# The last run's normalised rows turned on VectorE and through DRAM, ahead of two activations, in place of eight TensorE transposes

## The chip, the cores and the metric

One core of one Trainium2 chip runs the whole kernel. The metric is the time of one execution on the device in microseconds (us). Six actors matter. TensorE does the matrix products (PE in the profile, its weight loads are PEld). VectorE (DVE), ScalarE (ACT) and GpSimd (POOL) do the elementwise work. SyncE (SP) only issues DMA transfers and waits for the semaphores that guard them, and 16 DMA engines move the bytes. SBUF is the on-chip memory of 128 partitions, PSUM the memory into which TensorE writes.

## The reference

What is computed is a conditioned transformer block on x of shape (8, 256, 256): 8 batch rows, 256 tokens, 256 features, all float32. Cut to what matters:

```python
emb = jnp.dot(silu(t), ada_w) + ada_b
shift_msa, scale_msa, gate_msa, shift_mlp, scale_mlp, gate_mlp = jnp.split(emb, 6, axis=-1)
norm = _ln(x) * (1.0 + scale_msa[:, None]) + shift_msa[:, None]
h = gelu_exact(jnp.dot(norm, ssm_w1) + ssm_b1)                 # 256 -> 256
x = x + gate_msa[:, None] * (jnp.dot(h, ssm_w2) + ssm_b2)      # 256 -> 256
norm2 = _ln(x) * (1.0 + scale_mlp[:, None]) + shift_mlp[:, None]
hf = gelu_tanh(jnp.dot(norm2, ff_w1) + ff_b1)                  # 256 -> 512
x = x + gate_mlp[:, None] * (jnp.dot(hf, ff_w2) + ff_b2)       # 512 -> 256
```

Here `_ln` subtracts the mean of a row and multiplies with the reciprocal root of its variance.

## The kernel before, in words

The 8 batch rows are taken two at a time: a **group** is 512 tokens, held as four **tiles** of 128 tokens (one token on each partition) by 256 features. Tile t belongs to half hb = t // 2 of its group, one batch row. There are 8 **runs**: runs 0 to 3 are the first layer (hidden width 256) on groups 0 to 3, runs 4 to 7 the second layer (hidden width 512) on the same groups. `LAST` is run 7. Each run goes through these steps, and each step is a small function on its engine:

1. `ln_stats` (VectorE) and `ln_scales` (GpSimd): mean and reciprocal root of each token. GpSimd's last product of a run is `mean_rstd`.
2. `normalise` (ScalarE, line 298): xhat, four activations of 128x256, one for each tile.
3. `transpose_xhat` (TensorE, line 697): xhat has a token on each partition, and the product wants a feature on each partition. Eight transposes of 128x128 (two for each tile) against an identity matrix write `ps_tr` in PSUM.
4. `split_norm` (ScalarE, line 308, then VectorE, line 428): the turned xhat times its scale column, split into a rounded part `norm_hi` and the rest `norm_lo`, four instructions of 128x256 on each engine. The split is what makes three products in a reduced format add up to a float32 one.
5. `up(i, m)` (TensorE, lines 709, 710, 714): six products of 128x512 for each of the run's chunks m (128 hidden columns each), four of them with `norm_hi`, then two with `norm_lo`. `up(i, 0)` waits for all of `norm_hi` and, after the four, for all of `norm_lo`. A bank of PSUM must be free too: `up(i, m)` waits for `h_lo` of the chunk four places earlier.
6. `gelu` (ScalarE, line 318), `split_h` (ScalarE, line 325, then VectorE, line 436): the hidden values, split into `h_hi` and `h_lo`.
7. `down(i, hb)` (TensorE, lines 747 to 749): in a second-layer run 24 products of 128x256 for each half. The hidden values are the weights that TensorE loads here: 128 neighbouring columns of `h_hi` or `h_lo` make one tile. In the last run `down_tile` does the same 48 products tile by tile into `ps_last`.
8. `apply_gate` (VectorE, line 446), `add_bias` and `add_branch` (GpSimd, lines 634 and 641), and the store of the finished half (SyncE, line 276, for runs 4 to 6; line 282, tile by tile, for run 7).

The order of the work is written out by hand, one list for each engine; each engine takes its list in order, and semaphores tie the lists together. Around the change TensorE's list says up(6, 0), up(6, 1), down(5, 0), transpose_xhat(7), up(6, 2), up(6, 3), down(5, 1), the four up(7, m), down(6, 0), down(6, 1), and then the last run's 48 products. ScalarE's says split_norm(6), hidden_pair(5, 2) (gelu and split_h of chunks 2 and 3), normalise(7), hidden_pair(6, 0), split_norm(7), hidden_pair(6, 2). VectorE's says split_norm(6), split_h(5, 2), split_h(5, 3), apply_gate(4, 1), split_h(6, 0), split_h(6, 1), apply_gate(5, 0), split_norm(7), split_h(6, 2) and (6, 3), apply_gate(5, 1). SyncE, after all loads, has only the stores: of each half of runs 4, 5 and 6 as soon as GpSimd has added its branch (`residual_done`), then the four tiles of run 7.

Of the kernel before, what the change touches and what calls it, by code (L numbers as in the profile page):

```python
# [6 lines left out]
ACT = mybir.ActivationFunctionType  # L7
F32 = mybir.dt.float32
F32R = mybir.dt.float32r

P = 128
EPS = 1e-6
HALVES = 2


def conditioned_block_kernel(
# [8 lines left out]
    ff_w1: bass.AP,  # L25
    ff_w2: bass.AP,
    gate_scratch: bass.AP,
    out: bass.AP,
):
    B, S, D = x.shape  # L30
    KD = D // P
    CT = S // P
    NG = B // HALVES
    TILES = HALVES * CT
# [12 lines left out]

    BY_HALVES = 2

    SLOT = 32  # L50
    SLOTS = P // SLOT
    SIDE_BY_SIDE = ((0, GATE), (1, GATE), (1, SCALE), (1, SHIFT))

    with ExitStack() as ctx:
        def sb(name, shape, dt=F32):
            return ctx.enter_context(nc.sbuf_tensor(name, shape, dt))
# [102 lines left out]
        mean_rstd_done = sem("mean_rstd_done")  # L159
        xhat_ready = [sem(f"xhat_ready{i}") for i in range(RUNS)]  # L160
        transposed = sem("transposed")
        norm_hi_ready = sem("norm_hi_ready")
        norm_lo_ready = sem("norm_lo_ready")
        up_done = sem("up_done")
# [32 lines left out]
        def half_count(i, hb):  # L197

            return HALVES * i + hb + 1
# [5 lines left out]
        def norm_count(i, hb):  # L205

            return KD * half_count(i, hb)

        def tile_span(hb):
            return slice(CT * hb, CT * (hb + 1))  # L210

        def cols_of(hb):
            return slice(HT * hb, HT * (hb + 1))

        block = ctx.enter_context(nc.Block())

        @block.sync
        def _(sp):
            def load_ada(n, s):
                sp.dma_start(ada_sb[:, n, s], ada_w[:, n, s]).then_inc(ada_loaded[n][s], 16)  # L220

            def load_x(b):
                g, hb = b // HALVES, b % HALVES
                sp.dma_start(xres[:, g, tile_span(hb), :].rearrange("p c f -> p (c f)"),  # L224
                             x[b].rearrange("(p c) f -> p (c f)", c=CT)).then_inc(x_loaded[b], 16)

            def load_w(dst, w, signal):
# [44 lines left out]
            for i in range(NG, LAST):  # L272
                for hb in range(HALVES):
                    b = HALVES * group_of(i) + hb
                    sp.wait_ge(residual_done, half_count(i, hb))
                    sp.dma_start(out[b].rearrange("(p c) f -> p (c f)", c=CT),
                                 xres[:, group_of(i), tile_span(hb), :].rearrange("p c f -> p (c f)")
                                 ).then_inc(out_stored, 16)
            for t in range(TILES):
                hb, c = t // CT, t % CT  # L280
                sp.wait_ge(last_residual, t + 1)
                sp.dma_start(out[HALVES * (NG - 1) + hb].rearrange("(p c) f -> p c f", c=CT)[:, c, :],
                             xres[:, NG - 1, t, :]).then_inc(out_stored, 16)
            sp.wait_ge(out_stored, 16 * (HALVES * (NG - 1) + TILES))

        @block.scalar
        def _(act):
# [14 lines left out]
            def split_norm(i):  # L302
                if i > 1:
                    act.wait_ge(up_done, chunk(i - 2, M[layer_of(i - 2)] - 1))
                for hb in range(HALVES):
                    act.wait_ge(transposed, half_count(i, hb))
                    for k in range(KD):
                        act.activation(norm_hi[:, i % 2, k, cols_of(hb)], ps_tr[hb][:, k, :], ACT.Identity,  # L308
                                       scale=scale[:, k, half_count(i, hb) - 1:half_count(i, hb)]
                                       ).then_inc(norm_hi_ready, 1)  # L310

            def gelu(i, m):
# [72 lines left out]

            hidden_pair(5, 0)
            split_norm(6)
            hidden_pair(5, 2)
            normalise(7)

            hidden_pair(6, 0)
            split_norm(7)
# [6 lines left out]
        def _(dve):  # L399
# [25 lines left out]
            def split_norm(i, hb):  # L425
                dve.wait_ge(norm_hi_ready, norm_count(i, hb))
                for k in range(KD):
                    dve.scalar_tensor_tensor(  # L428
                        norm_lo[:, i % 2, k, cols_of(hb)], ps_tr[hb][:, k, :],
                        scale[:, k, half_count(i, hb) - 1:half_count(i, hb)],  # L430
                        norm_hi[:, i % 2, k, cols_of(hb)].bitcast(F32),
                        ALU.mult, ALU.subtract).then_inc(norm_lo_ready, 1)

            def split_h(i, m):
# [254 lines left out]
        def _(pe):  # L689
# [50 lines left out]
                                  start=False, stop=False)  # L740

            def down_tile(i, t, dst):
                n, rows = layer_of(i), slice(P * t, P * (t + 1))
                for m in range(M[n]):
                    if t % CT == 0:
                        pe.wait_ge(h_lo_ready, chunk(i, m))
                    pe.matmul(dst, h_hi[:, i % 2, m, rows], w_down_hi[n][:, m, :], start=(m == 0), stop=False)  # L747
                    pe.matmul(dst, h_hi[:, i % 2, m, rows], w_down_lo[n][:, m, :], start=False, stop=False)  # L748
                    mm = pe.matmul(dst, h_lo[:, i % 2, m, rows], w_down_hi[n][:, m, :],  # L749
                                   start=False, stop=(m == M[n] - 1))  # L750
                return mm

# [189 lines left out]
```

## Time and profile before

| what | us |
|---|---|
| median of the 3 runs shown | 96.97 |
| lowest and highest of them | 95.36 and 97.26 |
| the profiled execution's own time | 94.87 |
| its span (first to last instruction that the profile shows) | 92.7 |

The profiled execution is one more execution. 94.87 less 92.7, that is 2.17 us, lie around its span. All times of day in the rows ("66.17") are us from the start of the span. In a row of the timeline the first number is when an instruction (or a series of the same instruction) starts, the second how long it took; in square brackets stands how long the engine was idle before it, and what ended that. In the chain of waits a matmul counts from when the one before it ends, so its times stand some 0.15 us behind those of the timeline.

### The profile page before, as it was taken

What the parts mean: (1) busy time and instruction counts of PE and PEld (TensorE: products, weight loads), DVE (VectorE), ACT (ScalarE), POOL (GpSimd) and SP (SyncE); (2) the same over time, 40 slices, a digit from 0 to 9 for tenths busy, and PEclk for the clock granted to TensorE, in tenths of its full rate; (3) what the DMA queues carried; (4) which work ended last, traced back from release to release, by engine and by line L of the source; (5) the groups of instructions that cost most, each with busy time, mean ns of one, the idle gap of its engine ahead of it and who ended that gap; (6) DMA issues with size and microseconds to landing.
All of it is one profiled execution on the core that took longest, in us unless ns stands there. A gap on an engine that the chain in (4) does not pass through costs nothing.

```text
span 92.7 us, 1747 instructions
## 1 busy us (share of the span) xinstructions
PE 86.7 (94%) x584; PEld 75.9 (82%) x584; DVE 58.6 (63%) x161; ACT 63.4 (68%) x142; POOL 60.1 (65%) x74
## 2 busy tenths in 40 slices
PE   5999999989999999689999999999999999999960
PEld 3788795679889689469898998989989888999950
DVE  1489988593967973995895779630772505524660
ACT  2666888995997899918999997977387079500000
POOL 3056866487965899979989949999850294053100
PEclk9999999999999999999999999999999999999997
DMA  1999997249999900000000000030212020003422
GB/s 18 362 361 393 400 318 224 72 105 290 415 399 422 394 18 7 0 0 4 0 0 0 7 0 0 0 113 0 113 42 78 0 111 2 0 0 113 166 95 78
DMA packets 5565, 11.87 MB, mean 128 GB/s; under 512 B 742, under 2 KB 1446, under 8 KB 5558
## 3 DMA queue, kind: packets, MB, share of 16 engines
q1 hardware_dynamic: 5270, 11.50, 34.9%
q10 hardware_dynamic: 288, 0.28, 0.9%
q8 instruction: 4, 0.07, 0.3%
q14 instruction: 3, 0.02, 0.1%
HBM read 9.65 MB, written 2.13 MB: 127 GB/s over the span
## 4 chain that ended last, share of the span: by engine, by line
PE 57%; DMA 10%; DVE 9%; SPq 8%; POOL 6%; issue 6%; ACT 1%; POOLq 0%; ACTq 0%
DMA w_up<-in_ff_w_dram 10%; PE ps_down L747 8%; PE ps_up L714 8%; PE ps_down L748 8%; PE ps_down L749 8%; PE ps_up L710 7%; PE ps_up L709 7%; POOL xres L641 4%; PE ps_tr L697 3%; DVE norm_lo L428 3%; SPq L224 3%; SPq L220 2%; DVE stats L408 2%; DVE h_lo L436 1%; SPq L231 1%
## 5 line engine op out<-in xcount | busy, mean ns | idle before, releaser
L641 POOL TENSOR_TENSOR xres<-xres,branch 128x512 f32<-128x512 f32 x14 | 18.0, 1301 | 12.3 <-DVE branch L446 12.3
L747 PE MATMUL ps_down<-w_down_hi,h_hi 128*128 128x256 f32 x80 | 23.0, 288 | 0.4 <-DVE h_lo L436 0.4
L318 ACT ACTIVATE ps_up<-ps_up,up_bias 128x256 f32<-128x256 f32 x48 | 19.3, 464 | 5.6 <-PE ps_up L714 5.6
L436 DVE TENSOR_TENSOR h_lo<-ps_up,h_hi 128x512 fp32r<-128x512 f32 x24 | 15.5, 682 | 12.0 <-ACT h_hi L325 12.0
L748 PE MATMUL ps_down<-w_down_lo,h_hi 128*128 128x256 f32 x80 | 22.6, 283 | 0.0
L749 PE MATMUL ps_down<-w_down_hi,h_lo 128*128 128x256 f32 x80 | 22.6, 283 | 0.0
L634 POOL TENSOR_TENSOR xres<-xres,gate 128x512 f32<-128x512 f32 x16 | 20.4, 1301 | 0.2 <-DMA gate<-gate_scratch 0.2
L709 PE MATMUL ps_up<-norm_hi,w_up_lo 128*128 128x512 f32 x44 | 17.8, 404 | 0.0
L408 DVE BATCH_NORM_STATS2 stats<-xres 128x6 f32<-128x256 f32 x32 | 11.8, 416 | 9.3 <-POOL xres L641 6.5
L710 PE MATMUL ps_up<-norm_hi,w_up_hi 128*128 128x512 f32 x44 | 17.3, 392 | 0.0
L298 ACT ACTIVATE xhat<-xres,mean_rstd,rstd 128x256 f32<-128x256 f32 x28 | 14.8, 621 | 3.2 <-POOL mean_rstd L614 3.1
L747 PEld LDWEIGHTS ps_down<-w_down_hi,h_hi 128*128 128x128 f32 x80 | 15.3, 191 | 1.2 <-issue 0.6
L308 ACT ACTIVATE norm_hi<-ps_tr,scale 128x256 fp32r<-128x256 f32 x32 | 12.9, 495 | 4.8 <-PE ps_tr L697 4.8
L748 PEld LDWEIGHTS ps_down<-w_down_lo,h_hi 128*128 128x128 f32 x80 | 15.3, 191 | 0.3
L749 PEld LDWEIGHTS ps_down<-w_down_hi,h_lo 128*128 128x128 f32 x80 | 15.3, 191 | 0.0
L714 PE MATMUL ps_up<-norm_lo,w_up_hi 128*128 128x512 f32 x44 | 13.9, 396 | 1.4 <-DVE norm_lo L428 1.4
L428 DVE SCALAR_TENSOR_TENSOR norm_lo<-ps_tr,scale,norm_hi 128x256 fp32r<-128x256 f32 x32 | 13.3, 474 | 2.2 <-ACT norm_hi L308 2.2
L325 ACT ACTIVATE h_hi<-ps_up 128x512 fp32r<-128x512 f32 x24 | 13.3, 630 | 0.0
L609 POOL TENSOR_TENSOR rstd<-vareps,minus_half 128x4 f32<-128x4 f32 (+1 forms) x10 | 9.1, 911 | 4.2 <-DVE vareps L415 4.2
L446 DVE TENSOR_TENSOR branch<-ps_down,gate 128x512 f32<-128x512 f32 x14 | 9.5, 682 | 3.3 <-PE ps_down L749 2.5
L714 PEld LDWEIGHTS ps_up<-norm_lo,w_up_hi 128*128 128x128 f32 x44 | 8.0, 188 | 4.1 <-DVE norm_lo L428 2.2
L709 PEld LDWEIGHTS ps_up<-norm_hi,w_up_lo 128*128 128x128 f32 x44 | 8.3, 188 | 2.0 <-ACT norm_hi L308 0.4
(74 smaller groups left out, 105.6 us busy)
## 6 DMA issues: line engine op xcount, KB each, us to landing
gate<-gate_scratch SPq DMA_DIRECT2D x8, 512.0 KB, 7.9
xres<-in_x_dram SPq DMA_DIRECT2D x8, 256.0 KB, 5.3
out_dram<-xres SPq DMA_DIRECT2D x6, 256.0 KB, 2.0
ada_sb<-in_ada_w_dram SPq DMA_DIRECT2D x5, 256.0 KB, 6.0
w_up<-in_ff_w_dram SPq DMA_DIRECT2D x1, 512.0 KB, 9.1
w_down<-in_ff_w_dram SPq DMA_DIRECT2D x1, 512.0 KB, 6.0
out_dram<-xres SPq DMA_DIRECT2D x4, 128.0 KB, 1.7
ada_sb<-in_ada_w_dram ACTq DMA_DIRECT2D x1, 256.0 KB, 4.1
```

The costliest lines, as they stand in the source:

```text
L298: act.activation(xhat[:, i % 2, t, :], xres[:, group_of(i), t, :], ACT.Identity, bias=mean_rstd[:, i, t:t + 1], scale=rstd[:, i, t:t + 1]) ...
L318: act.activation(area, area, (ACT.Gelu, ACT.Gelu_apprx_tanh)[n], bias=up_bias[n][:, m, b:b + 1]).then_inc(gelu_done, 1)
L428: dve.scalar_tensor_tensor(norm_lo[:, i % 2, k, cols_of(hb)], ps_tr[hb][:, k, :], scale[:, k, half_count(i, hb) - 1:half_count(i, hb)], no ...
L436: dve.tensor_tensor(h_lo[:, i % 2, m, :], ps_up[bank(i, m)][:, :], h_hi[:, i % 2, m, :].bitcast(F32), ALU.subtract).then_inc(h_lo_ready, 1)
L634: pool.tensor_tensor(dst, dst, gate[:, row, 1:2, :].to_broadcast([P, CT, D]), ALU.add).then_inc(bias_added, 1)
L641: pool.tensor_tensor(dst, dst, branch[:, i % 2, hb, :, :], ALU.add).then_inc(residual_done, 1)
L709: pe.matmul(dst, w_up_lo[n][:, k, wcols], norm_hi[:, i % 2, k, :], start=(k == 0), stop=False)
L710: pe.matmul(dst, w_up_hi[n][:, k, wcols], norm_hi[:, i % 2, k, :], start=False, stop=False)
L714: mm = pe.matmul(dst, w_up_hi[n][:, k, wcols], norm_lo[:, i % 2, k, :], start=False, stop=(k == KD - 1))
L747: pe.matmul(dst, h_hi[:, i % 2, m, rows], w_down_hi[n][:, m, :], start=(m == 0), stop=False)
L748: pe.matmul(dst, h_hi[:, i % 2, m, rows], w_down_lo[n][:, m, :], start=False, stop=False)
L749: mm = pe.matmul(dst, h_lo[:, i % 2, m, rows], w_down_hi[n][:, m, :], start=False, stop=(m == M[n] - 1))
```

## The change

For run 7 alone (`TURNED = 7`) the eight transposes leave TensorE's list, and the turning is done in another way:

- ScalarE makes xhat of run 7 directly behind split_norm(6), ahead of hidden_pair(5, 2), where before it came behind it.
- VectorE, behind split_norm(6), has four new instructions `transpose` (one for each tile, 128x256): each square of 32 partitions by 32 features is turned in place, into the new tile `squares`. Its elements lie so that the two tiles of a half alternate: the write goes to every second element.
- SyncE, behind the store of run 4's first half, waits for the four, then stores `squares` to DRAM with four DMAs of 32 partitions each (128 KB, in pieces of 512 bytes), waits until they have landed, and loads the result as the new tile `turned` (128 partitions, 512 KB in all, in pieces of 2 KB). The store of run 4's second half, and all later ones, stand behind that.
- split_norm(7), on both engines, reads `turned` in SBUF where it read `ps_tr` in PSUM, and ScalarE's waits for the load.
- The columns of run 7's `norm`, `h_hi` and `h_lo` now lie with the two tiles of a half alternating. So the last run's weight loads take every second column of 256, where before they took 128 neighbouring ones.

The core of the diff:

```diff
+        squares = sb("squares", [P, D // SQ, HALVES, SQ, CT])
+        turned = sb("turned", [P, KD, GT])
...
+        def features_of(i, hb, k):
+
+            if i < TURNED:
+                return ps_tr[hb][:, k, :]
+            return turned[:, k, :].rearrange("q (p e) -> q p e", p=P // SQ)[:, :, CT * SQ * hb:CT * SQ * (hb + 1)]
...
+        def tile_cols(i, t, hidden):
+
+            if i < TURNED:
+                return hidden[:, P * t:P * (t + 1)]
+            return hidden[:, cols_of(t // CT)].rearrange("q (r c) -> q c r", c=CT)[:, t % CT, :]
...
+            def turn(i):
+
+                rows = xhat_scratch[i - TURNED].rearrange("(c q) (p e) -> p q c e", q=SQ, p=P // SQ)
+                sp.wait_ge(squares_ready, TILES * (i - TURNED + 1))
+                for p in range(P // SQ):
+                    sp.dma_start(rows[p], squares[SQ * p:SQ * (p + 1), :, :, :, :].rearrange("q c h j t -> q c (h j t)")
+                                 ).then_inc(squares_stored[i - TURNED], 16)
...
+                sp.wait_ge(squares_stored[i - TURNED], 16 * (P // SQ))
+                sp.dma_start(turned[:, :, :], xhat_scratch[i - TURNED].rearrange("(k q) t -> q k t", q=P)
+                             ).then_inc(turned_loaded[i - TURNED], 16)
...
+            store(4, 0)
+            turn(7)
+            store(4, 1)
...
+                if i >= TURNED:
+                    act.wait_ge(turned_loaded[i - TURNED], 16)
...
+            def turn_squares(i):
...
+                for t in range(TILES):
+                    dve.wait_ge(xhat_ready[i], t + 1)
+                    dve.transpose(squares[:, :, t // CT, :, t % CT], xhat[:, i % 2, t, :].rearrange("p (c j) -> p c j", j=SQ)
+                                  ).then_inc(squares_ready, 1)
...
             split_norm(6, 0)
             split_norm(6, 1)
+            turn_squares(7)
             split_h(5, 2)
...
-                    pe.matmul(dst, h_hi[:, i % 2, m, rows], w_down_hi[n][:, m, :], start=(m == 0), stop=False)
...
+                    pe.matmul(dst, tile_cols(i, t, h_hi[:, i % 2, m, :]), w_down_hi[n][:, m, :], start=(m == 0), stop=False)
...
             down(5, 0)
-            transpose_xhat(7, 0)
-            transpose_xhat(7, 1)
             up(6, 2)
```

Three places show what moves. The first is TensorE's list from the last products of down(5, 0) on (`ps_down`) to the first chunk of run 6 behind it (`ps_up`); before:

```order
L747 MATMUL ps_down<-w_down_hi,h_hi 128x256
L748 MATMUL ps_down<-w_down_lo,h_hi 128x256
L749 MATMUL ps_down<-w_down_hi,h_lo 128x256
L697 MATMUL ps_tr<-ident,xhat 128x128 x8
L709 MATMUL ps_up<-norm_hi,w_up_lo 128x512
L710 MATMUL ps_up<-norm_hi,w_up_hi 128x512
```

The same place of the changed kernel, whose lines have other numbers:

```order
L803 MATMUL ps_down<-w_down_hi,h_hi 128x256
L804 MATMUL ps_down<-w_down_lo,h_hi 128x256
L805 MATMUL ps_down<-w_down_hi,h_lo 128x256
L765 MATMUL ps_up<-norm_hi,w_up_lo 128x512
L766 MATMUL ps_up<-norm_hi,w_up_hi 128x512
```

The eight transposes are gone, and up(6, 2) stands directly behind down(5, 0).

The second is ScalarE's list from split_norm(6) (`norm_hi`) to split_norm(7); between them stand the activations of run 5's chunks 2 and 3 and of run 6's chunks 0 and 1 (`ps_up`, `h_hi`) and xhat of run 7. Before:

```order
L308 ACTIVATE norm_hi<-ps_tr,scale 128x256 x4
L318 ACTIVATE ps_up<-ps_up,up_bias 128x256 x4
L325 ACTIVATE h_hi<-ps_up 128x512 x2
L298 ACTIVATE xhat<-xres,mean_rstd,rstd 128x256 x4
L318 ACTIVATE ps_up<-ps_up,up_bias 128x256 x4
L325 ACTIVATE h_hi<-ps_up 128x512 x2
L308 ACTIVATE norm_hi<-ps_tr,scale 128x256 x4
```

And the same place of the changed kernel:

```order
L355 ACTIVATE norm_hi<-ps_tr,scale 128x256 x4
L342 ACTIVATE xhat<-xres,mean_rstd,rstd 128x256 x4
L365 ACTIVATE ps_up<-ps_up,up_bias 128x256 x4
L372 ACTIVATE h_hi<-ps_up 128x512 x2
L365 ACTIVATE ps_up<-ps_up,up_bias 128x256 x4
L372 ACTIVATE h_hi<-ps_up 128x512 x2
L355 ACTIVATE norm_hi<-turned,scale 128x256 x4
```

The four xhat activations now stand ahead of run 5's six, and the last four read `turned`.

The third is the end of SyncE's queue, from the last loads (of gates and weights) to the end. Before:

```order
L228 DMA w_down<-in_ff_w_dram 128x1024
L241 DMA gate<-gate_scratch 128x1024 [waits gates_stored0] x2
L241 DMA gate<-gate_scratch 128x1024 [waits gates_stored1] x4
L276 DMA out_dram<-xres 128x512 [waits residual_done] x6
L282 DMA out_dram<-xres 128x256 [waits last_residual] x4
```

And the same place of the changed kernel:

```order
L266 DMA gate<-gate_scratch 128x1024 [waits gates_stored1] x4
L313 DMA out_0_dram<-xres 128x512 [waits residual_done]
L302 DMA xhat_scratch<-squares 32x8x128 [waits squares_ready]
L302 DMA xhat_scratch<-squares 32x8x128 x3
L307 DMA turned<-xhat_scratch 128x2x512 [waits squares_stored7]
L313 DMA out_0_dram<-xres 128x512 [waits residual_done] x5
L326 DMA out_0_dram<-xres 128x256 [waits last_residual] x4
```

The four stores and the load of the turned rows stand behind the first store of the output and ahead of the other five.

## Rows read from the trace of the kernel before

**Rows 1.** The page, head and busy time of TensorE

```profile
span 92.7 us, 1747 instructions
PE 86.7 (94%) x584; PEld 75.9 (82%) x584; DVE 58.6 (63%) x161; ACT 63.4 (68%) x142; POOL 60.1 (65%) x74
```

**Rows 2.** The chain of waits that ended last: start, us, what

```profile
66.17 0.87 PE ps_tr L697 x8
67.05 0.23 PE ps_up L709
...
72.69 0.23 PE ps_up L709
...
83.91 0.12 PE ps_tr L747
...
89.55 0.13 PE ps_up L749
```

**Rows 3.** TensorE's timeline, first product of down(5, 0): start, us, what

```profile
63.14 0.28 PE L747 MATMUL ps_down<-w_down_hi,h_hi 128*128 128x256 f32 x1
```

**Rows 4.** ScalarE's timeline from split_norm(6) to split_norm(7)

```profile
54.58 1.70 ACT L308 ACTIVATE norm_hi<-ps_tr,scale 128x256 fp32r<-128x256 f32 x4
...
58.45 1.09 ACT L325 ACTIVATE h_hi<-ps_up 128x512 fp32r<-128x512 f32 x2
59.40 2.09 ACT L298 ACTIVATE xhat<-xres,mean_rstd,rstd 128x256 f32<-128x256 f32 x4
61.98 0.81 ACT L318 ACTIVATE ps_up<-ps_up,up_bias 128x256 f32<-128x256 f32 x2 [0.49 <-PE ps_up L714]
...
66.71 1.57 ACT L308 ACTIVATE norm_hi<-ps_tr,scale 128x256 fp32r<-128x256 f32 x4 [1.55 <-PE ps_tr L697]
```

**Rows 5.** GpSimd's timeline: the last scale of run 7, run 4's first half

```profile
56.61 0.20 POOL L614 TENSOR_TENSOR mean_rstd<-neg_mean,rstd 128x4 f32<-128x4 f32 x1
...
59.26 1.31 POOL L641 TENSOR_TENSOR xres<-xres,branch 128x512 f32<-128x512 f32 x1
```

**Rows 6.** VectorE's timeline in the same stretch

```profile
56.52 1.65 DVE L428 SCALAR_TENSOR_TENSOR norm_lo<-ps_tr,scale,norm_hi 128x256 fp32r<-128x256 f32 x4
59.09 1.29 DVE L436 TENSOR_TENSOR h_lo<-ps_up,h_hi 128x512 fp32r<-128x512 f32 x2 [0.92 <-ACT h_hi L325]
...
64.70 1.29 DVE L436 TENSOR_TENSOR h_lo<-ps_up,h_hi 128x512 fp32r<-128x512 f32 x2 [3.35 <-ACT h_hi L325]
...
67.58 1.66 DVE L428 SCALAR_TENSOR_TENSOR norm_lo<-ps_tr,scale,norm_hi 128x256 fp32r<-128x256 f32 x4 [0.62 <-ACT norm_hi L308]
```

**Rows 7.** Groups by line and shape: count, busy us, mean ns of one

```profile
L298 ACT ACTIVATE xhat<-xres,mean_rstd,rstd 128x256 f32<-128x256 f32 x28 | 14.8, 621 | 3.2 <-POOL mean_rstd L614 3.1
L308 ACT ACTIVATE norm_hi<-ps_tr,scale 128x256 fp32r<-128x256 f32 x32 | 12.9, 495 | 4.8 <-PE ps_tr L697 4.8
L421 DVE TENSOR_SCALAR xhat<-xres,meanvar,rstd 128x256 f32<-128x256 f32 x4 | 1.5, 408 | 0.0
```

**Rows 8.** SyncE's timeline, four DMA issues of 256 KB each in a row

```profile
5.10 1.91 SPq L220 DMA_DIRECT2D ada_sb<-in_ada_w_dram  x4
```

**Rows 9.** Stretches: length, busy (x) PE PEld DVE ACT POOL, PEclk, DMA share, GB/s

```profile
61.50:62.00 0.50, 0.50 (x3) 0.39 (x3) 0.00 (x0) 0.02 (x1) 0.50 (x2) 1.00 1.00 381
...
83.75:89.90 6.15, 5.91 (x50) 5.71 (x48) 3.44 (x8) 0.00 (x0) 1.30 (x1) 1.00 0.35 128
```

**Rows 10.** The page, DMA issues: KB each, median us from issue to landing

```profile
out_dram<-xres SPq DMA_DIRECT2D x6, 256.0 KB, 2.0
w_down<-in_ff_w_dram SPq DMA_DIRECT2D x1, 512.0 KB, 6.0
out_dram<-xres SPq DMA_DIRECT2D x4, 128.0 KB, 1.7
```

**Rows 11.** Issues of line 276 (stores of 256 KB) by line: spread to landing

```profile
DMA to landing us min/median/max: 2.0/2.0/3.5
```

**Rows 12.** Issues of line 241 (gate loads of 512 KB) by line

```profile
DMA to landing us min/median/max: 4.3/7.9/10.5
```

More of the change, by code:

```diff
@@ L27, in conditioned_block_kernel @@
     gate_scratch: bass.AP,
+    xhat_scratch: bass.AP,
     out: bass.AP,
@@ L48, in conditioned_block_kernel @@
     BY_HALVES = 2
+    TURNED = 7
+    SQ = 32
     SLOT = 32
@@ L161, in conditioned_block_kernel @@
         transposed = sem("transposed")
+        squares_ready = sem("squares_ready")
+        squares_stored = [sem(f"squares_stored{i}") for i in range(TURNED, RUNS)]
+        turned_loaded = [sem(f"turned_loaded{i}") for i in range(TURNED, RUNS)]
         norm_hi_ready = sem("norm_hi_ready")
@@ L270, in _, with store @@
                 spread_gates(i)
-            for i in range(NG, LAST):
-                for hb in range(HALVES):
[L274 to L278, printed above, removed]
+            def turn(i):
[4 more added lines that the diff above has]
+                                 ).then_inc(squares_stored[i - TURNED], 16)
+                if i > TURNED:
+                    sp.wait_ge(norm_lo_ready, norm_count(i - 1, HALVES - 1))
+                sp.wait_ge(squares_stored[i - TURNED], 16 * (P // SQ))
+                sp.dma_start(turned[:, :, :], xhat_scratch[i - TURNED].rearrange("(k q) t -> q k t", q=P)
+                             ).then_inc(turned_loaded[i - TURNED], 16)
+            def store(i, hb):
+                b = HALVES * group_of(i) + hb
+                sp.wait_ge(residual_done, half_count(i, hb))
+                sp.dma_start(out[b].rearrange("(p c) f -> p (c f)", c=CT),
+                             xres[:, group_of(i), tile_span(hb), :].rearrange("p c f -> p (c f)")
+                             ).then_inc(out_stored, 16)
+            store(4, 0)
+            turn(7)
+            store(4, 1)
+            for i in range(5, LAST):
+                for hb in range(HALVES):
+                    store(i, hb)
             for t in range(TILES):
@@ L304, in split_norm @@
                     act.wait_ge(up_done, chunk(i - 2, M[layer_of(i - 2)] - 1))
+                if i >= TURNED:
+                    act.wait_ge(turned_loaded[i - TURNED], 16)
                 for hb in range(HALVES):
-                    act.wait_ge(transposed, half_count(i, hb))
+                    if i < TURNED:
+                        act.wait_ge(transposed, half_count(i, hb))
                     for k in range(KD):
-                        act.activation(norm_hi[:, i % 2, k, cols_of(hb)], ps_tr[hb][:, k, :], ACT.Identity,
-                                       scale=scale[:, k, half_count(i, hb) - 1:half_count(i, hb)]
+                        act.activation(by_squares(i, norm_hi[:, i % 2, k, cols_of(hb)]), features_of(i, hb, k),
+                                       ACT.Identity, scale=scale[:, k, half_count(i, hb) - 1:half_count(i, hb)]
                                        ).then_inc(norm_hi_ready, 1)
@@ L387, in _ @@
             split_norm(6)
+            normalise(7)
             hidden_pair(5, 2)
-            normalise(7)
             hidden_pair(6, 0)
@@ L428, in split_norm @@
                     dve.scalar_tensor_tensor(
-                        norm_lo[:, i % 2, k, cols_of(hb)], ps_tr[hb][:, k, :],
+                        by_squares(i, norm_lo[:, i % 2, k, cols_of(hb)]), features_of(i, hb, k),
                         scale[:, k, half_count(i, hb) - 1:half_count(i, hb)],
-                        norm_hi[:, i % 2, k, cols_of(hb)].bitcast(F32),
+                        by_squares(i, norm_hi[:, i % 2, k, cols_of(hb)].bitcast(F32)),
                         ALU.mult, ALU.subtract).then_inc(norm_lo_ready, 1)
+            def turn_squares(i):
+                if i > TURNED:
+                    dve.wait_ge(squares_stored[i - 1 - TURNED], 16 * (P // SQ))
+                for t in range(TILES):
+                    dve.wait_ge(xhat_ready[i], t + 1)
+                    dve.transpose(squares[:, :, t // CT, :, t % CT], xhat[:, i % 2, t, :].rearrange("p (c j) -> p c j", j=SQ)
+                                  ).then_inc(squares_ready, 1)
             def split_h(i, m):
@@ L742, in down_tile @@
             def down_tile(i, t, dst):
-                n, rows = layer_of(i), slice(P * t, P * (t + 1))
+                n = layer_of(i)
                 for m in range(M[n]):
@@ L746, in down_tile @@
                         pe.wait_ge(h_lo_ready, chunk(i, m))
-                    pe.matmul(dst, h_hi[:, i % 2, m, rows], w_down_hi[n][:, m, :], start=(m == 0), stop=False)
-                    pe.matmul(dst, h_hi[:, i % 2, m, rows], w_down_lo[n][:, m, :], start=False, stop=False)
-                    mm = pe.matmul(dst, h_lo[:, i % 2, m, rows], w_down_hi[n][:, m, :],
+                    pe.matmul(dst, tile_cols(i, t, h_hi[:, i % 2, m, :]), w_down_hi[n][:, m, :], start=(m == 0), stop=False)
+                    pe.matmul(dst, tile_cols(i, t, h_hi[:, i % 2, m, :]), w_down_lo[n][:, m, :], start=False, stop=False)
+                    mm = pe.matmul(dst, tile_cols(i, t, h_lo[:, i % 2, m, :]), w_down_hi[n][:, m, :],
                                    start=False, stop=(m == M[n] - 1))
@@ L937 @@
     args.append(nc.dram_tensor("gate_scratch", (2, B, 2, D), _mybir.dt.float32, kind="Internal").ap())
+    args.append(nc.dram_tensor("xhat_scratch", (1, D, 2 * x.shape[1]), _mybir.dt.float32, kind="Internal").ap())
     args.append(nc.dram_tensor("out_0_dram", arrays["in_x_dram"].shape, _mybir.dt.float32, kind="ExternalOutput").ap())
```

2 lines of the change are left out of this document (added).

## The prediction

> **What bounds the kernel now.** I read the page's head first: TensorE is busy 86.7 of 92.7 us, 94% of the span, and no other engine over 68% [rows 1]. Next the chain of waits that ended last, to see whether TensorE's work lies on it where the change cuts. It does: the eight transposes of run 7 stand on the chain with 0.87 us, the next chunk of run 6 follows at once, and from there to the last product at 89.55 each piece of the chain is a TensorE product [rows 2]. So in this stretch the time is TensorE's own work, and an engine beside it matters only if it makes TensorE wait. Last I read the timelines of the other engines from 54 to 73 us for how early each value is there before TensorE needs it. The last 48 products come one every 0.12 us [rows 2] with the granted clock at 1.00, that is 2.4 GHz [rows 9].
>
> **The eight transposes.** They take 8 x 0.109 = 0.87 us, all of it on the chain [rows 2]. Behind them up(6, 2) needs only values made some 5 us earlier, so it moves up and everything behind it with it: **-0.87 us**, if nothing takes their place. The skill speaks against the change here: the Trainium skill, page "VectorE: DVE Perf Modes", section "Rules for kernel authors", says to turn a 128x128 block on TensorE where the result may go to PSUM, and calls VectorE's way the fastest only for a 32x32 one. The row gives 0.109 us for one 128x128 transpose, which agrees that TensorE's way is cheap; by the rule the detour has nothing to win, and the sum would be 0 at best. But the row is time of the one engine that bounds, and the detour costs engines that wait, so I hold to -0.87.
>
> **xhat made ahead.** ScalarE's four activations take 2.09 us [rows 4]. Before they began at 59.40, behind the six of run 5's chunks 2 and 3. Now they stand ahead of them, behind split_norm(6), which ends at 54.58 + 1.70 = 56.28. They need mean_rstd of run 7, which GpSimd ends at 56.61 + 0.20 = 56.81 [rows 5], so ScalarE idles half a microsecond and xhat is made from about 56.9 to 59.0. What is queued behind it slips: split_h(5, 2) and (5, 3) from 58.45 to about 60.4, ending at 61.5 instead of 59.54. VectorE's h_lo of these chunks, before from 59.09 to 60.38 [rows 6], ends at about 62.4. TensorE needs them in down(5, 0), which starts at 63.14 [rows 3]: chunk 2 six products of 0.12 later, at 63.9, chunk 3 at 64.2. They are there 1.5 us ahead, so this costs nothing. Gelu of run 6's chunk 0 starts at 61.98, after an idle 0.49 [rows 4], so ScalarE is back in step by then. apply_gate(4, 1), behind the h_lo, slips as far; its value is first needed by down(5, 1), 8 us later.
>
> **Squares on VectorE.** The trace has no such instruction. From below the nearest row is 128x256 from SBUF to SBUF at 0.41 us [rows 7]; from above, the 128x512 one with two inputs, 0.65 us each as a pair takes 1.29 [rows 6], taken up to 0.9 because the write skips every second element. That is 1.7 to 3.6 us for four, and less than nothing is out, since instructions are only added. I take 0.42, since the element count is that of the first row. VectorE is free of split_norm(6) at 56.52 + 1.65 = 58.17 [rows 6], xhat's last tile is there at 59.0, so the squares are ready at 59.9 (61.8 at worst). They fill a time in which VectorE waited for ScalarE, and even the worst puts chunk 2's h_lo at 62.5 and chunk 3's at 63.1, both in time. VectorE then still has 3.35 us idle before run 6's h_lo at 64.70 [rows 6], so nothing further slips.
>
> **Through DRAM.** SyncE takes its queue in order, and the store of run 4's first half stands ahead; it waits for GpSimd, which ends at 59.26 + 1.31 = 60.57 [rows 5]. So the squares are ready before SyncE gets to them. Five issues in a row, at 1.91 / 4 = 0.48 us each [rows 8], put the last of the four stores at about 62.5. From below it lands as a 128 KB store does, 1.7 us on [rows 10], at 64.2. From above, the four share the engines with the 256 KB store before them, and their pieces of 512 bytes may go at half of the 381 GB/s that the store shows [rows 9]: 512 KB at 190 GB/s are 2.8 us from 62.1 on, and half a microsecond to confirm, 65.4; the slowest store of the old kernel, 3.5 us [rows 11], gives 66.0. I take 64.9. The load of 512 KB follows. A 256 KB transfer alone took 2.0 us [rows 10], and 256 KB more at 381 GB/s add 0.7, so 2.7 from below; from above the quickest gate load of that size, 4.3 us, though others stood beside it [rows 12]. I take 3.3, nearer to the lone transfer, since nothing but one store is in flight: `turned` is there at about **68.2**, between 66.9 and 70.3.
>
> **Who waits for it.** split_norm(7) started at 66.71 on ScalarE and VectorE ended its part at 67.58 + 1.66 = 69.24, 2.5 us later [rows 4, 6]. Reading SBUF, ScalarE's activation of this size takes 621 ns against 495 from PSUM [rows 7], so I add 4 x 0.13: norm_hi is complete 2.1, norm_lo 3.0 us after the load. TensorE asks for norm_hi at the start of up(7, 0): 72.69 on the chain, 0.16 less at issue, 0.87 less for the transposes, so 71.66; for norm_lo four products of 0.23 later, at 72.58 [rows 2]. Both limits come out at the same: the load must land by **69.5**. At 68.2 there is 1.3 us of cover. Behind split_norm(7) on ScalarE stand gelu and split_h of run 6's chunks 2 and 3; started at 70.3 they end by 73, and their h_lo are needed by up(7, 2), which starts two chunks (12 x 0.23 = 2.8 us) behind up(7, 0), at 74.4. The store of run 4's second half, now behind the load on SyncE's queue, ends long before the last stores. Cost: nothing.
>
> **The weight loads of the last run.** Its 48 loads of 128x128 now take every second float32. No row shows such a load. The transposes bound a plain one: load and product of a pair take 0.109 us [rows 2], so a load hides behind a product of 0.12 with little to spare. From below the change is 0; from above a load that takes twice as long sets the pace at 0.218: 48 x (0.218 - 0.120) = +4.7 us. For "nothing" speaks that a product of 512 columns reads 4 bytes a column in 0.23 us [rows 2], 8.9 bytes a nanosecond on each partition, and the skipping load, 128 x 8 bytes in 0.109, spans 9.4, which is hardly more. I take 0. The Trainium skill, page "SBUF — State Buffer", section "Door 1: The DMA port swizzle", says that reads go at full rate while two of them fall into the same 16-byte line; every second float32 does that, so by it the sum gains no term. No run here shows it yet.
>
> **The sum.** -0.87 + 0 + 0 + 0 + 0: the profiled execution's 94.87 (span 92.7 and 2.17 around it) becomes 94.0. It lies 2.1 us under the median of the runs shown, 96.97; carried over as a difference, the median becomes **96.1**, 0.9% less. A measurement of this kernel can tell about 2% from no change, so this is a forecast of no visible change.
>
> **Rivals.**
> *A, the skipping weight loads set the pace* (slower). For it: 0.109 of 0.12 is already used. Against it: the comparison of bytes above. At twice the load it costs 4.7 - 0.87 = +3.8, so 100.8; at one and a half times, 48 x 0.044 = 2.1, so 98.2. It decides from 18 ns a product on, where 48 of them eat the 0.87. Chance 0.14.
> *B, the load lands late and TensorE waits at up(7, 0).* For it: loads of 512 KB took 6.0 and 7.9 in the middle [rows 10, 12]. Against it: those stood behind other loads. From 65.2 a load of 6.0 lands at 71.2, 1.7 late, so 97.8; one of 7.9 at 73.1, 3.6 late, so 99.7. It decides from a landing at 70.4 on. Chance 0.12.
> *C, the 0.87 is not gained at all*, because ScalarE, now with xhat ahead, delivers run 5's chunks late and TensorE stands in down(5, 0) instead. The cover of 1.5 us speaks against it. 97.0, chance 0.06.
>
> **How the numbers follow.** The forecast has 0.68. Its own range is 94.0 (the difference on the fastest execution known) to 97.3. Upward the range goes to 98.9, into B between the two loads and A between no cost and one and a half times; the rest of A and B, 0.11 together, is left out above, and 0.04 below. Faster by over 2%: 0.05, all from the forecast, where the runs themselves differ by 2%. Slower by over 2%, which needs 2.8 us of new cost: A 0.09, B 0.06, the forecast 0.01, so 0.16. The rest, 0.79, is within 2%.
>
> **What would show it.** Right: no `ps_tr` transposes between down(5, 0) and up(6, 2); xhat from 56.9; four squares of about 0.42 us that end before 60; `turned` landing between 66.9 and 69.5; no TensorE wait at up(7, 0); the last 48 products still at 0.12 us. Wrong: a pace above 0.14 us there, a wait of up(7, 0) for norm_hi or norm_lo, or a wait in down(5, 0) for h_lo.

## The result, and the profile after

| what | before | after |
|---|---|---|
| median, us (4 runs each, same chip) | 96.66 | 94.43 |
| lowest and highest | 95.36, 97.26 | 94.24, 95.83 |
| the profiled execution's own time | 94.87 | 94.24 |
| its span | 92.7 | 92.2 |

The ratio after to before is 0.989, with a 95% interval of 0.985 to 0.994: some 1% faster, which is less than the 2% from which a change counts as visible here. That is the forecast's 0.9%. Some executions take over 1.5% longer than the fastest of their kernel; all ratios and intervals here leave these out, so a ratio is not the quotient of the medians beside it. The median itself came 1.7 us lower than the 96.1 forecast, inside the range.

The chain of waits of the changed kernel (start, us, what) answers to [rows 2]:

```profile
60.78 0.12 PE ps_down L805
60.90 0.23 PE ps_up L765
...
66.40 0.12 PE ps_down L805
66.52 0.23 PE ps_up L765
...
72.02 0.12 PE ps_down L805
72.14 0.23 PE ps_up L765
...
83.36 0.11 PE ps_tr L803
...
89.00 0.13 PE ps_up L805
```

At 66.52 up(6, 2) starts right behind down(5, 0): the 0.87 us of transposes are gone and nothing stands in their place. At 72.14 up(7, 0) starts without a gap, so TensorE does not wait for the turned rows. The last 48 products take 5.77 us, 83.36 to 89.13, as they did before (83.91 to 89.68): 0.12 us each. They write into the memory of `ps_tr` and `ps_up`, so the profile names them so; lines 803 to 805 are the products of `down`, not transposes.

The span gained only 0.5 us. The rest was lost ahead of the change, in a part it does not touch: the load of the second layer's w_up is on both chains, first before, then after.

```profile
8.37 9.06 DMA w_up<-in_ff_w_dram
```

```profile
8.21 9.58 DMA w_up<-in_ff_w_dram
```

It landed at 17.43 in the one and 17.79 in the other, 0.36 us later, and up(6, 0) started 0.35 us later, at 60.90 where the chain before has

```profile
60.55 0.23 PE ps_up L709
```

So I compare a **stage**: from the first product of up(6, 0) to the end of the last product, both on the chain. Before it took 89.68 - 60.55 = 29.13 us, after 89.13 - 60.90 = 28.23, which is 0.90 less.

ScalarE's timeline answers to [rows 4]; the first number is the start, the second the length, and the idle time ahead of it stands in brackets:

```profile
57.25 2.08 ACT L342 ACTIVATE xhat<-xres,mean_rstd,rstd 128x256 f32<-128x256 f32 x4 [0.66 <-POOL mean_rstd L670]
...
60.66 1.08 ACT L372 ACTIVATE h_hi<-ps_up 128x512 fp32r<-128x512 f32 x2
62.33 0.81 ACT L365 ACTIVATE ps_up<-ps_up,up_bias 128x256 f32<-128x256 f32 x2 [0.59 <-PE ps_up L770]
...
69.42 1.71 ACT L355 ACTIVATE norm_hi<-turned,scale 128x256 fp32r<-128x256 f32 x4 [3.92 <-DMA turned<-xhat_scratch]
```

The last of these as a group, to set beside [rows 7] (count, busy us, mean ns of one):

```profile
L355 ACT ACTIVATE norm_hi<-turned,scale 128x256 fp32r<-128x256 f32 x4 | 1.7, 498 | 3.9 <-DMA turned<-xhat_scratch 3.9
```

VectorE's, to [rows 6]:

```profile
58.43 1.42 DVE L486 STREAM_TRANSPOSE squares<-xhat 128x256 f32<-128x256 f32 x4
...
61.29 1.29 DVE L491 TENSOR_TENSOR h_lo<-ps_up,h_hi 128x512 fp32r<-128x512 f32 x2 [1.44 <-ACT h_hi L372]
...
70.37 1.68 DVE L475 SCALAR_TENSOR_TENSOR norm_lo<-turned,scale,norm_hi 128x256 fp32r<-128x256 f32 x4 [3.06 <-ACT norm_hi L355]
```

And SyncE's, new in this stretch:

```profile
60.97 0.34 SPq L313 DMA_DIRECT2D out_dram<-xres  x1
61.35 2.03 SPq L302 DMA_DIRECT2D xhat_scratch<-squares  x4
65.26 0.39 SPq L307 DMA_DIRECT2D turned<-xhat_scratch  x1
```

xhat starts at 57.25, the four squares take 0.41 us each and end at 59.85, the stores have landed when the load is issued at 65.26, and ScalarE starts norm_hi at 69.42, when the load has landed. norm_hi is complete at 71.13 and norm_lo at 72.05; TensorE's timeline issues up(7, 0) at 71.98 and its first product with norm_lo at 72.91:

```profile
71.98 0.40 PE L765 MATMUL ps_up<-norm_hi,w_up_lo 128*128 128x512 f32 x1
...
72.91 0.62 PE L770 MATMUL ps_up<-norm_lo,w_up_hi 128*128 128x512 f32 x2
```

That leaves 0.85 us of cover.

### The profile page after: what moved, and what is told of

The parts are those of the page before. It is cut to its first block, busy times and chain, and to the rows that moved or that the text cites. A ratio compares the mean times of both kernels' runs of the same rounds, so it can differ in the third digit from the quotient of the medians.

```text
span 92.2 us, 1738 instructions
## 1 busy us (share of the span) xinstructions
PE 85.6 (93%) x576; PEld 74.9 (81%) x576; DVE 59.8 (65%) x165; ACT 63.2 (69%) x142; POOL 60.2 (65%) x74
## 4 chain that ended last, share of the span: by engine, by line
PE 56%; DMA 10%; DVE 9%; SPq 7%; POOL 6%; issue 6%; ACT 1%; POOLq 0%; ACTq 0%
DMA w_up<-in_ff_w_dram 10%; PE ps_down L803 8%; PE ps_up L770 8%; PE ps_down L805 8%; PE ps_down L804 8%; PE ps_up L766 7%; PE ps_up L765 7%; POOL xres L697 4%; DVE norm_lo L475 3%; SPq L249 3%; PE ps_tr L753 3%; SPq L245 2%; DVE stats L455 2%; DVE h_lo L491 1%; SPq L256 1%
## 5 line engine op out<-in xcount | busy, mean ns | idle before, releaser
L765 PE MATMUL ps_up<-norm_hi,w_up_lo 128*128 128x512 f32 x44 | 17.7, 402 | 0.0
L355 ACT ACTIVATE norm_hi<-ps_tr,scale 128x256 fp32r<-128x256 f32 x28 | 11.3, 490 | 3.9 <-PE ps_tr L753 3.9
L475 DVE SCALAR_TENSOR_TENSOR norm_lo<-ps_tr,scale,norm_hi 128x256 fp32r<-128x256 f32 x28 | 11.6, 474 | 1.6 <-ACT norm_hi L355 1.6
```

The lines of the kernel that those rows point to most:

```text
L475: dve.scalar_tensor_tensor(by_squares(i, norm_lo[:, i % 2, k, cols_of(hb)]), features_of(i, hb, k), scale[:, k, half_count(i, hb) - 1:half ...
L765: pe.matmul(dst, w_up_lo[n][:, k, wcols], norm_hi[:, i % 2, k, :], start=(k == 0), stop=False)
```

## The experiments

All stages are measured as above, each from one profile. Where up(6, 0) is not on the chain, its start is that of the timeline and 0.16 us, by which the chain stands behind:

| kernel | stage, us | against after |
|---|---|---|
| before | 29.13 | +0.90 |
| after | 28.23 | |
| transposes left out | 28.23 | 0.00 |
| transposes put back | 29.12 | +0.89 |
| xhat and squares behind | 28.43 | +0.20 |
| store held behind the load | 28.23 | 0.00 |
| GpSimd beside norm_lo | 28.76 | +0.53 |
| turned behind the second store | 31.30 | +3.07 |
| every 16th float32 | 33.14 | +4.91 |
| every 4th float32 | 33.68 | +5.45 |

**Only the transposes left out.** The kernel before without run 7's eight transposes. ScalarE's wait for them goes too, so run 7's norm is made from what run 6 left in `ps_tr`.

```diff
             down(5, 0)
-            transpose_xhat(7, 0)
-            transpose_xhat(7, 1)
             up(6, 2)
```

> The kernel before with run 7's eight transposes left out and nothing in their place: run 7's norm is made from run 6's turned values, so this leaves out the turning of run 7. Theory (the whole gain is the transposes' 0.87 us on TensorE's chain, and the detour is fully hidden): 0.87 us less than before, ratio 0.991, the same as the changed kernel within 0.3%, and from up(6, 0) to the last product 0.9 us less. Rival (the detour costs something that the transposes' time pays for): faster than the changed kernel by that cost, ratio below 0.985. Rival (the transposes cost nothing and the gain came from elsewhere): ratio 1.000.

Its median was 95.31 (10 runs), the ratio to before 0.995 with 0.990 to 1.000: above the 0.991 expected, and too wide to tell the theory from no gain at all. The stage decides. Its first and last line on the chain are

```profile
61.24 0.23 PE ps_up L709
...
89.34 0.13 PE ps_up L749
```

which makes 28.23 us, exactly that of the changed kernel. So taking the transposes away explains all of the gain, and the whole detour costs TensorE nothing.

**Both.** The changed kernel with the eight transposes put back where they were, their result unused.

```diff
             down(5, 0)
+            transpose_xhat(7, 0)
+            transpose_xhat(7, 1)
             up(6, 2)
```

> The changed kernel with the eight transposes of run 7 put back on TensorE where they stood, their result unused: the detour and the transposes are both paid. Theory (the detour is hidden): ratio to before 1.000 within 0.5%, the transposes back on the chain with 0.87 us, and up(7, 0) finds norm_hi ready 1.7 us ahead instead of 0.85. Rival (something else of the change, the earlier xhat or the reading from SBUF, brings the gain): ratio 0.991 still. Rival (the detour has a hidden cost): above 1.005.

Its median was 96.15 (10 runs), the ratio 1.002 with 0.996 to 1.008. The stage is 29.12, that of before, and the chain shows the transposes in their old place:

```profile
61.84 0.23 PE ps_up L765
...
67.34 0.12 PE ps_down L805
67.46 0.87 PE ps_tr L753 x8
68.33 0.23 PE ps_up L765
...
90.83 0.13 PE ps_up L805
```

The two runs together settle the first term.

**Turned behind the second store.** SyncE's queue in another order.

```diff
             store(4, 0)
-            turn(7)
             store(4, 1)
+            turn(7)
```

> The changed kernel with SyncE's order changed: the turning through DRAM stands behind the store of run 4's second half instead of ahead of it. That store waits for GpSimd until 64.7, so the four stores begin at about 65.1 instead of 61.35, the load lands at about 73.2 instead of 69.4 and norm_hi is complete at 74.9, while up(7, 0) could issue at 72.0. Theory (the cover of the load is 0.85 us and each us beyond it is paid in full): TensorE waits 2.9 us at up(7, 0), ratio to before 1.02 (2.0 us slower than before). Rival (the wait is filled by the 48 products behind it or by ScalarE's slack): ratio 0.99 to 1.00. Rival (the idle TensorE also loses clock): ratio above 1.03, with a granted clock below 1.00 behind the wait.

It took 98.85 us (4 runs), ratio 1.034 with 1.027 to 1.042, more than the 1.02 expected. The store waits for GpSimd, and the four stores of the squares wait behind it until 66.41. Then the chain runs over the whole detour:

```profile
67.94 2.38 DMA xhat_scratch<-squares
...
70.34 4.01 DMA turned<-xhat_scratch
...
74.44 1.71 ACT norm_hi L355 x4
...
76.28 0.47 PE ps_up L765
```

TensorE stood idle for 2.83 us ahead of 76.28, where 2.9 were expected. This is rival B brought about by the order: the wait is real, and one place in SyncE's list decides over it. The ratio is that of the last rival (above 1.03), but its cause is not there: the granted clock is 1.00 behind the wait, in this window (columns as in [rows 9]) and in all later ones.

```profile
76.00:78.00 2.00, 1.72 (x8) 1.44 (x9) 1.05 (x3) 2.00 (x7) 0.00 (x0) 1.00 0.03 8
```

The stage lies 2.17 us above that of before (31.30 against 29.13), the median 3.5 (98.85 against 95.35). The rest is lost ahead of the stage, which this profile begins 1.67 us later (62.22 against 60.55): TensorE's first product of line 765 starts at 17.69, in the changed kernel at 14.96, though the two differ only in SyncE's order behind 60 us. Why is open; what the order costs is read from the stage.

**xhat and the squares back in their later places.** xhat again behind run 5's chunks 2 and 3 on ScalarE, the squares behind these chunks on VectorE.

```diff
-            normalise(7)
             hidden_pair(5, 2)
+            normalise(7)
...
-            turn_squares(7)
             split_h(5, 2)
             split_h(5, 3)
+            turn_squares(7)
```

> The changed kernel with xhat of run 7 back behind hidden_pair(5, 2), and the squares behind split_h(5, 3): only the way of turning is changed, not the place. xhat's last tile is then there at about 62.2, the squares at 62.5, the four stores begin 1.2 us later than in the changed kernel and the load lands at 70.6. Theory (0.85 us of cover): TensorE waits about 0.3 us at up(7, 0), ratio 0.994. Rival (the earlier xhat is what makes it work at all): ratio 1.00 or above. Rival (the cover is larger than read): 0.991.

Median 94.61 (10 runs), ratio 0.990 with 0.985 to 0.995. The chain is the profile of a cover used up:

```profile
72.04 0.12 PE ps_down L805
72.15 0.43 PE ps_up L765
72.58 0.23 PE ps_up L766
```

The first product of up(7, 0) counts 0.43 instead of 0.23, a wait of 0.20 us where 0.3 was expected. The ratio could not tell this from a larger cover. Making xhat ahead buys about a microsecond of cover, of which only 0.2 is needed here.

**The skipping weight loads.** Two kernels in which the last run's loads take every 4th float32 (16 bytes apart), and every 16th (64 bytes apart, over all four chunks).

```diff
-            return hidden[:, cols_of(t // CT)].rearrange("q (r c) -> q c r", c=CT)[:, t % CT, :]
+            return hidden.rearrange("q (r c) -> q c r", c=4)[:, t, :]
```

For every 16th the step is `c=16` over the four chunks joined, and TensorE first waits for `h_lo` of all four; the chain shows no gap there.

> The changed kernel with every fourth instead of every second column in the last run's 48 weight loads (16 bytes apart instead of 8). The loads take other columns of the same tiles, so this changes what the last run multiplies. In the changed kernel the 48 products kept 0.12 us each, 5.64 us together. Theory (a load is paced by its 128 elements, not by the bytes that they span): 5.6 to 5.8 us again. Rival (the reads are paced by the 16-byte lines that they touch, and two hits in one line made the skipping free): each load then touches twice the lines of the changed kernel's; the pace goes up to 0.2 and the 48 products to 9.6 us or so, 4 us more in the span.

> The same with every sixteenth column over all four chunks (64 bytes apart); the loads take other columns of the same tiles, so this changes what the last run multiplies. Theory (paced by elements): 5.6 to 5.8 us for the 48 products. Rival (paced by lines): as with every fourth column, since each element has a line of its own in both; no further growth. A third reading (paced by the bytes spanned): four times the cost of every fourth column.

They took 100.61 and 100.42 us in one execution each, beside 95.64 for the kernel before. The groups by line and shape of the last run's weight loads, in the changed kernel (every 2nd), then at every 4th, then at every 16th (count, busy us, mean ns of one):

```profile
L804 PEld LDWEIGHTS ps_tr<-w_down_lo,h_hi 128*128 128x128 f32 x8 | 1.6, 195 | 0.0
```

```profile
L804 PEld LDWEIGHTS ps_tr<-w_down_lo,h_hi 128*128 128x128 f32 x8 | 2.6, 329 | 0.0
```

```profile
L808 PEld LDWEIGHTS ps_tr<-w_down_lo,h_hi 128*128 128x128 f32 x8 | 2.5, 313 | 0.0
```

With every 4th, a product comes each 0.234 us on the chain (84.42 to 95.64 for 48), with every 16th each 0.223 (84.64 to 95.32), where neighbouring columns and every second one give 0.120. Had the bytes spanned been the price, 64 bytes apart would have cost four times what 16 do; it costs no more. So the price begins between 8 and 16 bytes and does not grow from there. That agrees with the Trainium skill, page "SBUF — State Buffer", section "Door 1: The DMA port swizzle", which has reads at full rate while two of them fall into the same 16-byte line. The same note lets one stride 4 float32 for free, which the 329 ns at 16 bytes do not bear out. No step between 8 and 16 bytes was run, so where in between the price begins is not shown. Each of the two is one execution; the granted clock in the 48 products is 1.00 in both.

**The store behind the load, held until it has landed.**

```diff
             turn(7)
+            sp.wait_ge(turned_loaded[0], 16)
             store(4, 1)
```

> The changed kernel with SyncE waiting for the load of the turned rows to land before it issues the store of run 4's second half, so that the load has the DMA engines to itself. In the changed kernel the load took 4.1 us, 0.8 more than predicted, with that store (256 KB) 0.4 us behind it. Theory (the store's share of the engines cost the 0.8): 3.3 to 3.5 us. Rival (a load of this shape from DRAM takes that long by itself): 4.0 to 4.2. The span stays the same either way, since the load has cover: from up(6, 0) to the last product 28.2 us.

One execution, 94.42 us. The load landed 3.6 us after its issue instead of 4.1, as SyncE shows, which goes on to the held store at 68.94:

```profile
65.36 0.39 SPq L307 DMA_DIRECT2D turned<-xhat_scratch  x1
68.94 0.84 SPq L313 DMA_DIRECT2D out_dram<-xres  x2
```

That lies between the two readings, nearer the theory. The other profiles agree: with a store issued 0.4 us behind it a load took 4.0 to 4.2 us, with none so close 3.5 and 3.6 (three loads in the two kernels below in which run 6 is turned too). So the store beside it costs 0.5 us, and the rest of the difference to my 3.3 is the load's own.

**Run 6 turned in the same way.** `TURNED = 6`; SyncE's `turn(6)` stands ahead of all stores, run 7's xhat behind run 5's chunks, both norm splits of run 6 behind these.

```diff
-    TURNED = 7
+    TURNED = 6
...
+            turn(6)
             store(4, 0)
             turn(7)
...
             down(4, 0)
-            transpose_xhat(6, 0)
-            transpose_xhat(6, 1)
```

> Run 6 turned in the same way too, in the hope of a second 0.87 us: xhat of run 6 where it is made now, its squares behind split_h(4, 3), SyncE's turning of run 6 ahead of the first store, and run 5's chunks 2 and 3, xhat and squares of run 7 moved ahead of split_norm(6), which now waits for the load. Reckoned from the changed kernel's trace: xhat from 50.5 to 52.7, squares at 53.05, stores landed at 57.0, load at 60.3 to 61.1, norm_hi complete at 62.0 to 62.8, where up(6, 0) could issue at 59.9. Theory (the chain through DRAM takes 8 us and run 6 has 3 us less room than run 7): TensorE waits 2.1 to 2.9 us at up(6, 0), so 1.2 to 2.0 slower than the changed kernel, ratio to before 1.004 to 1.012. Rival (the chain fits): 0.982, a version better than both.

It took 102.27 us (4 runs), ratio 1.068 with 1.056 to 1.080, far above the expected. The load and the 2.83 us wait of up(6, 0) came as reckoned. Two things had not been. VectorE's tile view gives the shortest, median and longest of the four norm_lo, first this kernel, then the changed one:

```profile
L476 DVE SCALAR_TENSOR_TENSOR norm_lo<-turned,scale,norm_hi x4: 500/1487/1495, 61.9 to 65.2; 128x256 fp32r<-128x256 f32 x4
```

```profile
L475 DVE SCALAR_TENSOR_TENSOR norm_lo<-turned,scale,norm_hi x4: 479/482/485, 70.4 to 71.6; 128x256 fp32r<-128x256 f32 x4
```

And TensorE's granted clock fell. The windows of this kernel (length, busy of PE, PEld, DVE, ACT, POOL, then the clock, DMA share, GB/s):

```profile
60.00:62.00 2.00, 0.00 (x0) 0.00 (x0) 1.96 (x6) 1.95 (x5) 2.00 (x2) 1.00 0.22 82
62.00:64.00 2.00, 1.17 (x3) 1.00 (x4) 2.00 (x3) 0.69 (x2) 2.00 (x3) 0.57 0.93 251
64.00:66.00 2.00, 0.88 (x3) 0.16 (x1) 2.00 (x2) 0.00 (x0) 2.00 (x2) 0.50 0.40 104
66.00:68.00 2.00, 1.29 (x3) 1.09 (x4) 0.66 (x1) 0.03 (x1) 1.79 (x2) 0.50 0.13 19
...
70.00:72.00 2.00, 2.00 (x11) 1.90 (x9) 0.11 (x1) 1.47 (x4) 0.00 (x0) 0.50 0.37 142
```

GpSimd was busy without a gap beside the slow norm_lo (its 2.00 of 2.00), while in the changed kernel it was idle from 68.74 to 75.13:

```profile
75.13 1.29 POOL L697 TENSOR_TENSOR xres<-xres,branch 128x512 f32<-128x512 f32 x1 [6.39 <-DVE branch L501]
```

That led to the next two kernels.

**GpSimd beside norm_lo, in the changed kernel.**

```diff
             add_branch(5, 0)
+            pool.wait_ge(turned_loaded[0], 16)
+            add_bias(7)
             add_branch(5, 1)
-            add_bias(7)
```

> The changed kernel, with GpSimd's two additions of run 7's bias held until the turned rows have landed, so that they stand beside VectorE's norm_lo of run 7. In the changed kernel GpSimd is idle there and the four norm_lo take 1.68 us, from 70.37 to 72.05, 0.85 ahead of TensorE's need. If reading both inputs from SBUF beside a busy GpSimd is slow, as the kernel with two turned runs suggests (four in 4.74 us): the four take 2.4 us or more, the cover is gone, and TensorE waits 0 to 0.5 us for norm_lo in up(7, 0); GpSimd's own additions take more than 1.28 us each. If the two engines do not disturb each other: 1.68 us again, GpSimd 1.28 each, no wait. In both cases the median is within 1% of the changed kernel's, since little of it reaches TensorE.

Median 94.93 (4 runs), ratio 0.988 with 0.974 to 1.001. The four took 2.85 us instead of 1.68, and TensorE's timeline has a wait for them:

```profile
L475 DVE SCALAR_TENSOR_TENSOR norm_lo<-turned,scale,norm_hi x4: 473/546/1512, 70.6 to 73.0; 128x256 fp32r<-128x256 f32 x4
```

```profile
73.49 0.73 PE L771 MATMUL ps_up<-norm_lo,w_up_hi 128*128 128x512 f32 x2 [0.24 <-DVE norm_lo L475]
```

One of the four took 1512 ns, the others little more than their 482: it stood still for about 1 us, most of one of GpSimd's additions. GpSimd's two additions took 2.73 us where they take 2.57 alone. The Trainium skill, page "SBUF — State Buffer", section "SBUF: two separate sides", says that VectorE with two inputs in SBUF and GpSimd reading SBUF exclude each other for a whole instruction; this row agrees. The stage grew by 0.53 us.

**GpSimd held, with two runs turned.**

```diff
+            pool.wait_ge(norm_lo_ready, norm_count(6, 1))
             add_bias(5)
             add_branch(4, 1)
```

> The kernel with two turned runs, with GpSimd's additions behind run 4's first half held until VectorE has made norm_lo of run 6, so that GpSimd is idle beside it. If GpSimd made those four slow (4.74 us), they take 1.7 us now, and TensorE's wait for them in up(6, 0) of some 1.4 us goes, while the 2.8 us wait for norm_hi stays: a time some 1.5 us or more under that kernel's 102.3, and further down if the clock of 1.2 GHz that followed came from that wait. If the slowness has another source (the load's or the stores' own traffic), the four still take 4 us or more and the time stays at 102.

Median 99.47 (4 runs), ratio 1.037 with 1.028 to 1.046: 2.8 us less than without the hold. In TensorE's timeline the way from the first product of up(6, 0) to the start of the last product is 29.77 us against 33.79, 4.0 less; ahead of it this profile is 1.1 us behind. VectorE is back at 1.65 us for the four, so GpSimd, and not the load's or the stores' traffic, had made them slow. The clock still falls, for a shorter time:

```profile
63.10 1.65 DVE L476 SCALAR_TENSOR_TENSOR norm_lo<-turned,scale,norm_hi 128x256 fp32r<-128x256 f32 x4
```

```profile
64.00:66.00 2.00, 2.00 (x7) 1.55 (x8) 0.76 (x2) 0.00 (x0) 1.17 (x1) 0.68 0.93 225
66.00:68.00 2.00, 2.00 (x6) 1.62 (x5) 0.00 (x0) 0.81 (x2) 2.00 (x3) 0.50 0.14 29
68.00:70.00 2.00, 2.00 (x16) 1.86 (x16) 0.08 (x1) 1.44 (x4) 2.00 (x3) 0.97 0.83 315
```

No kernel tried was measurably faster than the changed one.

## Why the prediction was right, point by point

- **The transposes, -0.87.** Shown by two kernels, one from each side: 0.90 and 0.89 us of the stage. The rule of the Trainium skill for a 128x128 block (page "VectorE: DVE Perf Modes", section "Rules for kernel authors") is right about the work (VectorE alone spent 1.42 us in its timeline, and then there is DRAM; TensorE had spent 0.87) and does not decide here, since VectorE's time was idle time and TensorE's was not.
- **xhat ahead, 0.** Run 5's h_lo end at 61.29 + 1.29 = 62.58, predicted 62.4; down(5, 0) starts on the chain at 63.65, with no gap in it. Rival C is out.
- **Squares, 0.42 each.** 0.414, ready at 59.85 (59.9). Of the two bounds the nearest row was right; beside it (408 ns) writing every second element shows no cost. The 0.65 us under the upper bound is half of an overlapping pair; one such instruction takes 0.68, which the 0.9 covers.
- **Through DRAM.** Stores landed at 65.26; predicted 64.9, and 0.35 of the difference is the later start. The 512-byte pieces went at 183 to 308 GB/s from 62.5 to 64.5, 0.5 to 0.8 of the 381 of [rows 9]. The half microsecond "to confirm" came from no row; here no bytes moved from 65.0 to 66.0, and SyncE went on at 65.26. **The load's 3.3 us was the term that was mis-sized:** it took 4.1, because the store I wrote off as "nothing but one store" took 0.5, and the load alone 3.6. So part of what rival B warned of was real (its prices start from a landing at 65.2, where the sum has 64.9), and norm_hi could start only at 69.42, at the edge of the 66.9 to 69.5 that I had named.
- **Who waits.** The opposite error hid that: I added 0.13 us to each norm_hi for reading SBUF, from xhat's 621 ns against 495 of norm_hi [rows 7]. It took 498 ns, so SBUF is not slower there. xhat's rows have one more input column (`mean_rstd` beside `rstd`); whether that makes it longer was not tried. The quicker norm_hi raised the limit for the load by 0.4 us: of a predicted 1.3 us of cover 0.85 are left, where the load's error alone would have left 0.5. That the two errors partly cancelled is luck, though the first one alone would not have made TensorE wait.
- **Weight loads, 0.** Right, but my argument (8.9 against 9.4 bytes a nanosecond) was wrong: by it, 64 bytes apart would have to cost more than 16. The rule of the Trainium skill, page "SBUF — State Buffer", section "Door 1: The DMA port swizzle", of two reads in one 16-byte line, which stood beside the sum, agrees with 195 ns at 8 bytes and 329 at 16. Rival A was one step of the stride away: priced at 4.7 us, it measured 5.5.
- **The sum.** The profiled execution came to 94.24 for 94.0. The median came to 94.43 for 96.1 because I carried the gain over to a median of three runs, 96.97, that lay high: in the three later sessions before had medians of 95.35 (25 runs), 95.64 and 95.75 (7 each). Single runs of before go from 94.9 to 97.3, and what differs between profiles beside the stage lies in the first 18 us: w_up landed after 9.0 to 9.9 us, and TensorE's first product in the line of `up` (765 in the changed kernel) started at 14.9 to 17.7. The ratio, free of that base, was forecast well.

What the prediction did not see at all is that norm_lo, now with both inputs in SBUF, is exposed to GpSimd. It costs nothing only because GpSimd happens to be idle from 68.74 on.

## What to carry to other kernels

Work on the engine that bounds can be worth a much longer detour over idle engines, if the cover is counted at each stop; here 8 us from the first store to the split bought 0.9. Such a detour leaves thin covers behind (0.85 us here), which one place in a DMA queue or another engine's instruction beside it can use up, so write them down. And compare a stage that starts behind the noisy part of a kernel: 28.23 and 29.13 came back within 0.01 us, where medians of 10 runs left half a per cent open.

## What was not expected of the hardware

- VectorE's 128x256 with two inputs in SBUF takes 0.48 us beside an idle GpSimd and up to 1.5 beside a busy one, while the same instruction with one input in PSUM keeps 474 ns as a mean of 28, several of them beside a busy GpSimd.
- A wait of TensorE of 2.75 and 2.83 us was followed by the low clock, 1.2 GHz, in the two kernels with two turned runs, but not in the kernel turned behind the second store, whose wait was just as long (2.83). What tells them apart was not tried and stays open.
- A weight load of 128x128 float32 takes the same with neighbouring columns and with every second (192 and 195 ns in the profile), and 313 to 329 from 16 bytes apart on.
